# Cross-attention with an expert FFN: two rounded parts and two heads per pass through the PE array in place of three bf16 parts and one head, copies inside SBUF, and the products with V in halves of 256 queries

## What was changed

Q and K are split into two parts rounded to fp32r (high and low), and three products of parts are kept, so one head takes 48 rows (50 with the two rows of the negated maximum). Two heads lie at partitions 0 and 64 of one tile and are issued one after another into two PSUM banks, both for the maxima and for the scores. The operands of these matmuls are four bytes wide, no longer two. The parts are moved into this layout by copies from SBUF to SBUF, 96 of 16 partitions each for K and 96 for the queries of a chunk; the two DRAM tensors go. The maximum's reduction takes two heads of 402 columns and gives two values where it took two pieces of one head and gave one. The products with V are issued for 256 queries at a time, with scores and maxima between the halves. `AHEAD` goes from 8 to 12. In the prologue ScalarE writes the high part straight from PSUM, VectorE or GpSimd the low part, and the order of the projections is changed; the later chunks' layer norm is applied by ScalarE.

```diff
-    TERMS_Q = "hmlhmh"
-    TERMS_K = "hhhmml"
+
+
+    TERMS_Q = "hlh"
+    TERMS_K = "hhl"
     NT = len(TERMS_Q)
     KR = NT * D
     ROWS = KR + 2
+    HALF = P // 2
+    NP = H // 2
+    PG = HG // 2
+    KIN = PG * 2 * NT * 16
 
     KN = [401, 400, 400, 400]
     assert sum(KN) == KEYS
     KO = [sum(KN[:n]) for n in range(len(KN))]
 
-    MW = 401
-    MO = [0, 400, 800, 1200]
+    MW = 402
+    MO = [0, 400, 800, 1199]
...
-    AHEAD = 8
+    AHEAD = 12
     TURN_AFTER = 3
 
 
 
-    ORDER = ("mvmsssms", "vmssmss")
-    LATE_ORDER = "ssvss"
-
-    HELD = 4
+
+
+    ORDER = ("SmvSmv", "SmvSmvm")
+    LATE_ORDER = "SvSv"
+
+    HELD = 2
...
-        r_kq = sb("r_kq", [P, H * KEYS + NG * HG * QC], bf16)
-        kpack = r_kq[:, 0:H * KEYS].rearrange("p (h k) -> p h k", h=H)
-        qbuf = r_kq[:, H * KEYS:].rearrange("p (g j q) -> p g j q", g=NG, j=HG)
+
+        r_kq = sb("r_kq", [P, NP * KEYS + NP * QC], f32r)
+        kpack = r_kq[:, 0:NP * KEYS].rearrange("p (h k) -> p h k", h=NP)
+        qbuf = r_kq[:, NP * KEYS:].rearrange("p (h q) -> p h q", h=NP)
+        kpack_in, qbuf_in = kpack.bitcast(fp32), qbuf.bitcast(fp32)
...
-        k_dram = nc.dram_tensor("k_terms", (C, NT, KEYS), bf16, kind="Internal").ap()
-        q_dram = nc.dram_tensor("q_terms", (C, NT, TOK), bf16, kind="Internal").ap()
...
+        def low_by_dve(item):
+
+            kind, n, b = item
+            return b == 0 and (kind == "k" or kind == "q" and n == 0)
...
+            def move_terms(p, terms, part, tile, to, loaded):
+
+                for t in range(NT):
+                    if terms[t] == part:
+                        for j in range(2):
+                            b, r = divmod(2 * p + j, HB)
+                            row = j * HALF + t * D
+                            sp.dma_start(to[row:row + D, p, :],
+                                         tile["hl".index(part)][r * D:(r + 1) * D, b, :]).then_inc(loaded[p], 16)
+
+            def move_k(p):
+
+                b = 2 * p // HB
+                wait_high(sp, ("k", len(KN) - 1, b))
+                move_terms(p, TERMS_K, "h", [k_part[:, s, :, :] for s in range(2)], kpack_in, kin_s)
+                wait_low(sp, ("k", len(KN) - 1, b))
+                move_terms(p, TERMS_K, "l", [k_part[:, s, :, :] for s in range(2)], kpack_in, kin_s)
+
+            def move_q(n, p):
+
+                b = 2 * p // HB
+                wait_high(sp, ("q", n, b))
+                move_terms(p, TERMS_Q, "h", [q_part[:, n % 3, s, :, :] for s in range(2)], qbuf_in, q_s)
+                wait_low(sp, ("q", n, b))
+                move_terms(p, TERMS_Q, "l", [q_part[:, n % 3, s, :, :] for s in range(2)], qbuf_in, q_s)
...
+            for p in range(NP):
+                move_q(0, p)
+                move_k(p)
...
+                    if kind == "q" and n == 3:
+
+                        for p in range(b * NP // CB, (b + 1) * NP // CB):
+                            act.wait_ge(q_s[p], 2 * NT * 16)
+                    act.activation(stage[:, staged % STAGES, 0:w], ps[:, bank, 0:w], ACT.Identity, bias=bias)
+                    act.activation(high, ps[:, bank, 0:w], ACT.Identity, bias=bias).then_inc(pre_a, 1)
...
+            def split_low(item):
+
+                kind, n, b = item
+                part, o, w = parts_of(item)
+                wait_high(dve, item)
+                dve.scalar_tensor_tensor(part(1)[:, b, o:o + w].bitcast(f32r), ps[:, pre_bank(PRE.index(item)), 0:w],
+                                         (bk_sb if kind == "k" else bq_sb)[:, b:b + 1], part(0)[:, b, o:o + w],
+                                         ALU.add, ALU.subtract).then_inc(pre_v, 1)
...
-                _, j, t, half = item
-                dve.reduce_max(half_max[:, g, j * TQ + t, half:half + 1], ps[:, bank:bank + 2, 0:MW],
-                               AX.XY).then_inc(max_s, 1)
-                if (j, t, half) == (HG - 1, TQ - 1, 1):
+                _, pair, t, piece = item
+                dve.tensor_reduce(part_max[:, g, pair * TQ + t::PG * TQ, piece:piece + 1], ps[:, bank:bank + 2, 0:MW],
+                                  AX.X, ALU.max).then_inc(max_s, 1)
...
-                _, j, t, half = item
-                if (j, t, half) == (0, 0, 0):
-
-                    pe.wait_ge(q_s[g], c * 16 + (unit // NG + 1) * 16)
-                for k in range(2):
-                    o = MO[2 * half + k]
-                    last = pe.matmul(ps[:, bank + k, 0:MW], qbuf[0:KR, g, j, t * P:(t + 1) * P],
-                                     kpack[0:KR, g * HG + j, o:o + MW], start=True, stop=True)
+                _, pair, t, piece = item
+                p, o = g * PG + pair, MO[piece]
+                if (t, piece) == (0, 0):
+
+                    pe.wait_ge(q_s[p], c * (2 * NT * 16) + (unit // NG + 1) * (2 * NT * 16))
+                for j in range(2):
+                    rows = slice(j * HALF, j * HALF + KR)
+                    last = pe.matmul(ps[:, bank + j, 0:MW], qbuf[rows, p, t * P:(t + 1) * P],
+                                     kpack[rows, p, o:o + MW], start=True, stop=True)
                 last.then_inc(mrow_s, 1)
 
-            def scores(c, s, j):
+            def scores(c, s, pair):
+
+                g, kt = divmod(s, KT)
+                cols = P if kt < KT - 1 else KLAST
+                if kt == 0 and pair == 0:
+
+                    pe.wait_ge(rows_s[g], c * 64 + 64)
+                p = g * PG + pair
+                for j in range(2):
+                    e = s * HG + pair * 2 + j
+                    if e >= NE:
+
+                        pe.wait_ge(prob_s, c * (SLOTS * HG) + e - NE + 1)
+                    rows = slice(j * HALF, j * HALF + ROWS)
+                    pe.matmul(ps[0:cols, e % NE, :], kpack[rows, p, kt * P:kt * P + cols], qbuf[rows, p, :],
+                              start=True, stop=True).then_inc(score_s, 1)
+
+            def times_v(c, s, half):
 
                 g, kt = divmod(s, KT)
                 rows = P if kt < KT - 1 else KLAST
-                if kt == 0 and j == 0:
-
-                    pe.wait_ge(rows_s[g], c * 32 + 32)
-                e = s * HG + j
-                if e >= NE:
-
-                    pe.wait_ge(prob_s, c * (SLOTS * HG) + e - NE + 1)
-                pe.matmul(ps[0:rows, e % NE, :], kpack[0:ROWS, g * HG + j, kt * P:kt * P + rows],
-                          qbuf[0:ROWS, g, j, :], start=True, stop=True).then_inc(score_s, 1)
-
-            def times_v(c, s):
-
-                g, kt = divmod(s, KT)
-                rows = P if kt < KT - 1 else KLAST
-                if kt == 0:
-
-                    pe.wait_ge(att_s, c * NG + g + 1)
-                pe.wait_ge(prob_s, c * (SLOTS * HG) + (s + 1) * HG)
+                if half == 0:
+                    if kt == 0:
+
+                        pe.wait_ge(att_s, c * NG + g + 1)
+                    pe.wait_ge(prob_s, c * (SLOTS * HG) + (s + 1) * HG)
+                cols = slice(half * (QC // 2), (half + 1) * (QC // 2))
                 for j in range(HG):
+
                     v = v_all[0:rows, kt, (g * HG + j) * VW:(g * HG + j) * VW + COL]
-                    last = pe.matmul(ps[j * COL:(j + 1) * COL, V_BANK, :], v, probs[0:rows, s % PR, j, :],
-                                     start=(kt == 0), stop=(kt == KT - 1))
-                last.then_inc(pv_s, 1)
+                    last = pe.matmul(ps[j * COL:(j + 1) * COL, V_BANK, cols], v, probs[0:rows, s % PR, j, cols],
+                                     start=(kt == 0 and half == 0), stop=(kt == KT - 1), skip_group_check=True)
+                if half:
+                    last.then_inc(pv_s, 1)
...
-                        if what == "s":
-                            scores(c, s, order[:k].count("s"))
+                        if what == "S":
+                            scores(c, s, order[:k].count("S"))
                         elif what == "v" and s >= LAG:
-                            times_v(c, s - LAG)
+                            times_v(c, s - LAG, order[:k].count("v"))
```

More of the change, by code:

```diff
@@ L247, in cross_attention_then_expert_ffn @@
         parts_p = sem("parts_ready_pool")
[L248 to L252, removed]
+        kin_s = [sem(f"k_loaded{p}") for p in range(NP)]
+        q_s = [sem(f"q_loaded{p}") for p in range(NP)]
         rows_s = [sem(f"max_rows_loaded{g}") for g in range(NG)]
@@ L307, in cross_attention_then_expert_ffn @@
         NEED = len(PRE)
-        PRE += [("k", n, 1) for n in range(len(KN))] + [("v", n, 0) for n in range(KT)]
-        PRE += [("x_t", 1, b) for b in range(CB)]
         GAP = len(PRE)
-        PRE += [("q", 0, 1)]
+        PRE += [("k", n, 1) for n in range(len(KN))] + [("q", 0, 1)] + [("v", n, 0) for n in range(4)]
         for n in range(1, NC):
-            PRE += [("q", n, 0)] + [("x_t", n + 1, b) for b in range(CB) if n + 1 < NC] + [("q", n, 1)]
+            PRE += [("x_t", n, b) for b in range(CB)]
```

(128 more changed lines are left out.)

175 lines of the change are left out of this document (56 added, 119 removed).

## What the kernel has to compute

```python
# x: (1, 2048, 256) fp32; ctx_1024: (1, 1601, 256) fp32; 16 heads of 16
x = x + xattn(layernorm(x), ctx_1024, wq, bq, wk, bk, wv, bv, wo, bo)
x = x + ffn(layernorm(x), Wr, br, W1, b1, W2, b2)

def xattn(dec, enc, ...):
    q, k, v = dec @ wq + bq, enc @ wk + bk, enc @ wv + bv       # each split into 16 heads of 16
    score = einsum('bhqd,bhkd->bhqk', q, k) / sqrt(16)
    ctx = einsum('bhqk,bhkd->bhqd', softmax(score, axis=-1), v)
    return ctx @ wo + bo

def ffn(x, ...):                                                # 8 experts, hidden width 1024
    e = argmax(mean(x, axis=1) @ Wr + br)                       # one expert for the whole sequence
    return relu(x @ W1[e] + b1[e]) @ W2[e] + b2[e]
```

## The kernel as it stood

| | us |
|---|---|
| time, median of 3 runs | 847.71 (842.91 to 847.79) |
| span of the profiled execution | 839.7 |
| PE busy | 801.4 (95%) |
| VectorE busy | 619.2 (74%) |
| ScalarE busy | 527.3 (63%) |
| GpSimd busy | 68.8 (8%) |
| chain that ended last | PE 84%, VectorE 8%, DMA 4% |
| DMA | 37.30 MB; share of 16 engines' span 15.6% in all, about 0.77 from 48.8 to 115 us |
| first maximum product (L1131) | starts at 48.7 |
| first product with V (L1159) | starts at 96.6, last at 719.6 |

### Its profile

How to read it: one execution, slowest core, us unless ns; L and a number is a source line. 1 busy time by engine, 2 the same in 40 slices (tenths; PEclk the granted TensorE clock), 3 DMA queues, 4 the chain that set the end, 5 groups by cost and what they waited for, 6 DMA issues and landing times.

```text
span 839.7 us, 13801 instructions
## 1 busy us (share of the span) xinstructions
PE 801.4 (95%) x4459; PEld 334.5 (40%) x4459; DVE 619.2 (74%) x824; ACT 527.3 (63%) x999; POOL 68.8 (8%) x84
## 2 busy tenths in 40 slices
PE   5978999999989999999899999999999998989998
PEld 4633333333323333333233333333333233558998
DVE  2899888788868887888778788888888654866331
ACT  2534677777757777776667777766777667246440
POOL 4244430000000000000000000000000000016000
PEclk9989899999989999999899999999999999989999
DMA  8697900000010000000000000010000000030001
GB/s 237 153 247 199 338 21 27 20 7 21 8 28 1 23 5 27 1 27 20 10 3 25 20 7 21 7 27 1 8 1 8 0 7 1 8 106 2 26 33 45
DMA packets 30390, 37.30 MB, mean 44 GB/s; under 512 B 4535, under 2 KB 25344, under 8 KB 30320
## 3 DMA queue, kind: packets, MB, share of 16 engines
q1 hardware_dynamic: 28638, 33.91, 14.2%
q0 software_dynamic: 720, 2.33, 0.8%
q10 hardware_dynamic: 962, 0.14, 0.1%
HBM read 20.60 MB, written 13.31 MB: 40 GB/s over the span
## 4 chain that ended last, share of the span: by engine, by line
PE 84%; DVE 8%; DMA 4%; issue 1%; ACT 1%; SPq 1%; DVEq 0%; ACTq 0%
PE ps L1159 24%; PE ps L1146 23%; PE ps L1131 22%; DVE half_max L889 5%; PE ps L1333 2%; PE ps L1332 2%; PE ps L1331 2%; PE ps L1311 2%; PE ps L1316 2%; PE ps L1312 2%; DMA r_p<-in_ctx 2%; PE ps L1195 2%; DMA r_kq<-q_terms 1%; PE ps L1067 1%; PE ps L1179 1%
## 5 line engine op out<-in xcount | busy, mean ns | idle before, releaser
L889 DVE TENSOR_REDUCE half_max<-ps 128x1 f32<-128x802 f32 x512 | 487.2, 988 | 109.3 <-PE ps L1131 108.2
L754 ACT ACTIVATE r_p<-ps 128x512 f32<-128x512 f32 (+1 forms) x832 | 432.0, 602 | 167.3 <-PE ps L1146 167.0
L1131 PE MATMUL ps<-r_kq 96*128 96x401 bf16 x1024 | 266.5, 344 | 13.7 <-DVE half_max L889 5.0
L1146 PE MATMUL ps<-r_kq 98*128 98x512 bf16 (+1 forms) x832 | 265.0, 390 | 2.5 <-ACT r_p L754 2.1
L1159 PE MATMUL ps<-r_p,v_all 128*32 128x512 f32 (+1 forms) x1664 | 222.1, 607 | 0.4
L1131 PEld LDWEIGHTS ps<-r_kq 96*128 96x128 bf16 x1024 | 81.2, 99 | 240.9 <-DVE half_max L889 165.4
L1146 PEld LDWEIGHTS ps<-r_kq 98*128 98x128 bf16 (+1 forms) x832 | 81.1, 100 | 140.9 <-ACT r_p L754 88.9
L659 POOL TENSOR_TENSOR xs<-xs,b_row 128x256 f32<-128x256 f32 x16 | 17.3, 1120 | 640.2 <-DMA b_row<-in_L_ffn_b 640.2
L1159 PEld LDWEIGHTS ps<-r_p,v_all 128*32 128x32 f32 (+1 forms) x1664 | 33.1, 108 | 61.0 <-ACT r_p L754 28.9
L1036 DVE TENSOR_TENSOR hid<-r_c,hid 128x512 fp32r<-128x512 f32 x32 | 25.0, 794 | 34.6 <-ACT hid L787 34.3
L800 ACT ACTIVATE r_c<-ps,b_sb 128x512 f32<-128x512 f32 x32 | 21.9, 688 | 26.3 <-PE ps L1316 23.9
(11 more groups left out here) (112 smaller groups left out, 412.6 us busy)
## 6 DMA issues: line engine op xcount, KB each, us to landing
r_kq<-q_terms SPq DMA_DIRECT2D x16, 384.0 KB, 3.4
r_kq<-k_terms SPq DMA_DIRECT2D x4, 1200.8 KB
q_terms<-r_q SPq DMA_DIRECT2D x8, 384.0 KB, 6.8
k_terms<-r_c SPq DMA_DIRECT2D x4, 600.4 KB, 8.9
xs<-in_x SPq DMA_DIRECT2D x4, 512.0 KB, 11.9
q_terms<-r_q SPq DMA_DIRECT2D x8, 256.0 KB, 7.1
xs<-in_x POOLq DMA_DIRECT2D x1, 2048.0 KB, 11.5
r_c<-r_c SPq DMA_DIRECT2D x64, 32.0 KB
```

Of the source, the lines that this page charges most:

```text
L754: act.activation(probs[0:rows, s % PR, j, :], ps[0:rows, e % NE, :], ACT.Exp, scale=SCALE).then_inc(prob_s, 1)
L889: dve.reduce_max(half_max[:, g, j * TQ + t, half:half + 1], ps[:, bank:bank + 2, 0:MW], AX.XY).then_inc(max_s, 1)
L1131: last = pe.matmul(ps[:, bank + k, 0:MW], qbuf[0:KR, g, j, t * P:(t + 1) * P], kpack[0:KR, g * HG + j, o:o + MW], start=True, stop=True)
L1146: pe.matmul(ps[0:rows, e % NE, :], kpack[0:ROWS, g * HG + j, kt * P:kt * P + rows], qbuf[0:ROWS, g, j, :], start=True, stop=True).then_inc ...
```

## Measured

Change in run time: +10.9%.

| | before | after |
|---|---|---|
| time, median | 842.9 us (839.98 to 847.79) | 943.5 us (932.72 to 1004.72) |
| ratio | | 1.109, 95% interval 1.104 to 1.114 |
| span of the profiled execution, its own time | 839.7 us | 1003.0 us, 1004.7 us |
| VectorE, ScalarE busy | 619.2, 527.3 us | 612.6, 543.2 us |
| DMA | 37.30 MB | 26.56 MB |

The change made the kernel 10.9% slower; 751 us had been forecast. Executions of one kernel differ here by how long the granted clock stays low, so medians are over all runs, ratios and their intervals over the runs within 1.5% of the kernel's fastest, and the profiled execution after the change is the slowest of its five (mean clock 0.729, against 0.80 to 0.81 in those near 935 us).

The account below looks back on a forecast made before the run. The prediction took TensorE's stream to bound the loop, VectorE close behind and the limit afterwards. Three chunks −69, last chunk −25, prologue −3, the 110 us behind the loop unchanged: 847.7 − 97 = 751 us, range 725 to 798.

Parts of the forecast that it names:

- Two heads in separate halves of the array should stream together.: Loop, TensorE: matmuls of two heads overlap, as four heads' products with V do, eight matmul records in 1.07 us.
- Maxima and scores then cost half: 0.44 + 0.43.: Loop, per slot on TensorE: maxima fall from 0.89 to 0.44 us, four scores from 0.85 to 0.43 us.
- the milder form: Loop, TensorE: four-byte weight loads are partly exposed, giving 780 to 800 us; no separate chance given.
- The products with V came out as forecast: Loop, per slot on TensorE: columns kept, a second start-up gained, about 1.15 us where it was 1.00.
- The sum of about 2.4 us a slot in place of 2.0: Loop, TensorE: the sum of products with V, maxima and scores falls from 2.75 to about 2.0 us a slot.
- VectorE becomes the limit: 138 us a chunk.: Loop: VectorE's reductions and group ends need 131 us a chunk, 138 with imperfect interleaving, from 161; three chunks give −69.
- The last chunk falls to 123.: Last chunk of the loop: having fewer maxima, it falls from about 148 to 123 us, −25.
- The prologue: -3.: Before the loop: DRAM round trip goes, first group's maxima cost VectorE 44 us, some splitting moves; net −3 us.
- The strongest way to be slower: Loop, TensorE: halves don't overlap because four-byte weight loads run serially; slot 3.25 us, kernel near 875; slower by over 1%: 0.06.

## Review

### Why the prediction was wrong

**The main cause: the clock of TensorE. This was the failed step.** The prediction summed the loop from durations at the full clock, 2.4 GHz, and had no term for the clock: the 0.98 in the trace of before was treated as a property of the chip and not of the kernel. The kernel before ran its loop at a granted clock of 0.98 to 1.00, the changed one at 0.59 to 0.80 by chunk in the execution shown (1003 us), and at 0.78 on the mean in one of 932.8 us. Its slot (four scores, about five maxima products and one set of products with V, 52 of them in a chunk of 512 queries) takes 2.4 us at the full clock, less than the roughly 3.0 us before, and 4.1 us at half clock, 1.2 GHz. By the clock's mean it spent over 60% of the loop at half clock in the first of these executions and about 44% in the second. Two things work together:

- *What drops the clock* is shown. The products with V in two halves let the last product of a group of heads end at the end of a slot, while ScalarE stood waiting for it with its exponentials behind it. TensorE then idled for a free score bank at the changes of groups, for 0.7 to 1.2 us in the first three chunks (14.3 us in 15 waits over the loop), and every fall of the clock in the first three chunks came behind such a change or the loop's end. With ScalarE's take of that product moved by three exponentials, and nothing else, the kernel took 840.3 us in place of 938.7 (and 845.3 before the change on the same chip), and the clock rose from 0.81 to 0.91. In its first three chunks the clock then fell only at the loop's end. The Trainium skill describes the kind for another kernel ("TensorE: Matmul & The Clock Gate", A second HAM failure mode: psum-queue depth-cycling): short idle times of TensorE between groups of matmuls, as it goes round PSUM banks, make the clock swing between its two levels. The trace agrees, with 1.21 us of idling and a fall behind it.
- *What keeps it low* was narrowed down. The kernel before has stalls too, up to 2.5 us, and its clock is back after 7 us; with pauses like the changed kernel's put into it, it lost 25 us and each added fall lasted 3.4 us. In the changed kernel's loop a fall lasted up to 99 us in the slower of two executions and up to 55 in the other. With the maxima of the kernel before computed from 64 rows in place of 96, the recovery after the same stalls took 31 and 41 us, at the same count of instructions and columns, and the stretch ahead of the first product with V, with the first maxima in it, ran at half clock for 78 us in place of 14. The time rose from 842.5 to 947.4 us, about half of it by slower work at the full clock (an estimate from 1.30 us a reduction in place of 1.18). With the changed kernel's matmuls in another order, so that neighbours of one kind used the same half of the array, the clock stayed at half for most of the loop (mean 0.57) and the kernel took 1353.8 us, although the array streamed more. Shown is that matmuls over no more than half of the rows, in kernels that also alternate between tile shapes, come with slow recovery; these runs do not separate the rows from the shape changes and the short gaps at them, so why the clock stays low is open. Four-byte operands can be ruled out as a necessary part, since the run with 64 rows had bf16 there.

**"Two heads in separate halves of the array should stream together."** Right. Two scores last 0.50 us together, one 0.47 on the mean.

**"Maxima and scores then cost half: 0.44 + 0.43."** Too small. From start to start at the full clock a pair of scores costs 0.34 us in place of the 0.21 assumed, and a pair of maxima 0.28 in place of 0.18. The weight loads took 185 ns each, near the 190 assumed, and in the timeline those of a pair start with its matmuls and not ahead of them; how much of the surplus is theirs and how much comes with the change of tile shape was not separated. This is the milder form that the prediction put at 780 to 800 us. The products with V came out as forecast, two times 0.57 against 1.15. The sum of about 2.4 us a slot in place of 2.0 is about what VectorE needs, so it cost little by itself.

**"VectorE becomes the limit: 138 us a chunk."** Right at the full clock. In 110 us of it, with the take moved, 104 reductions were done, 1.06 us each, or 135 us for a chunk's 128. With the loop end's fall in it a chunk took 147 to 149 us. The chunk before was put at 161 us and took 157 by the same measure, so 4 us of each chunk's forecast gain were not there to be had.

**"The last chunk falls to 123."** Wrong by 45 us even without the pauses: with the take moved it took 168 us, against 152 before by the same measure. Some 34 us of it ran at half clock (its mean was 0.90), which cost about 14 us (an estimate, at 1 − 2.4/4.1 = 0.41 us lost in each) and so most of the 16 by which it is longer than before. The rest of the miss was in the forecast itself: the final slots carry the closing work (spreading the denominators, the output projection) on TensorE, which two heads at a time do not shorten. In its last 60 us or so only 56 exponentials ran, and 63 in a like stretch of the kernel before.

**"The prologue: -3."** The first product with V started at 107 us and not at 96.6, so it was +10. The DRAM round trip went, DMA moved 26.56 MB in place of 37.30, and the first maxima product started 17 us earlier, at 31.8 in place of 48.7. But from there to the first product with V 75 us passed in place of 48, and VectorE waited 27 us for maxima products where it had waited 4. What TensorE lost there was not taken apart.

Put together for the kernel with the take moved (span 831 against 839.7): prologue +10, three chunks 433 in place of 471, so -38, last chunk +16, the rest +3 or so: about -9. Of the three chunks' 433 us some 61 still ran at half clock, which at the same 0.41 cost about 25 us (an estimate): without them the chunks would be near the 138 forecast. Of the forecast change of -97 us about -9 is then left without the pauses, and it is +101 with them (842.9 to 943.5).

**The strongest way to be slower** named in the prediction, halves that do not overlap, was not what happened, and the clock was not among its rivals.

### What to carry to other kernels

A change that makes TensorE's work thinner can lose the clock that it was costed with: price the loop at both levels of the clock, and look for every place where the new order of work leaves the engine idle for a microsecond. When a product that another engine waits for is issued in pieces, move the place of that wait along with its last piece. Matmuls packed into row halves save streaming time, but here the clock came back after a stall far more slowly with them than with matmuls over 96 rows, so stalls that were harmless before have to go first.

### What the runs showed of the hardware

- A pause of TensorE of 0.8 to 1.2 us could be enough for the granted clock to go to 0.50, though not always: with 15 such waits put into the kernel before, five falls were added. It came back within 3.4 to 7 us where the loop's matmuls ran over 96 to 128 rows, after 31 to 78 us where the maxima ran over 64 rows, and after 3.4 to 99 us where maxima and scores ran over 48 to 50 rows in halves of the array.
- In windows in which the clock was 0.50 throughout, TensorE was busy in 10.00 of 10 us by the records, so the busy share of a profile does not show the half clock.
- Alternating between 64-row and 98-row matmuls in bf16 costs about 0.1 us at each change at the full clock (two maxima products 0.45 us to the next kind's start in place of 0.36, two scores 0.54 in place of 0.43).
